# The first weight of each expert tile: fetched from HBM by SyncE instead of copied by VectorE

## The edit

Each tile's first weight (128 x 512, 256 KB) is fetched from HBM by a DMA that SyncE issues right behind the tile's load, after reading the tile's expert into a register and, from tile 4 on, waiting until TensorE has done the first product four tiles before. The resident copy `W1`, its load of 2 MB and the VectorE copy are taken out. TensorE waits for the fetch ahead of the first product, and for VectorE's copy of the second weight only ahead of the second.

```diff
@@ SBUF and semaphores
-        W1 = sb("W1", [P, E * FF])
-        w1_in, w2_in, b1_in, b2_in = sem("w1_in"), sem("w2_in"), sem("b1_in"), sem("b2_in")
+        w2_in, b1_in, b2_in = sem("w2_in"), sem("b1_in"), sem("b2_in")
+        w1_here = [sem(f"w1_here{n}") for n in range(4)]
+        w1_rows = exp_w1.rearrange("e d f -> (e d) f")
@@ SyncE, start of the kernel
-            sp.dma_start(W1[:, :].rearrange("d (e f) -> d e f", e=E), exp_w1.rearrange("e d f -> d e f")).then_inc(w1_in, 16)
@@ SyncE, load(turn, k)
                 sp.dma_start(tile_in[:, k, :], rows[bass.ds(r, P), :]).then_inc(loaded[k], 16)
+                w = sp.value_load(expert_of[0:1, bass.ds(i, 1)], min_val=0, max_val=(E - 1) * FF)
+                if later(i, 4):
+                    sp.wait_ge(hid_ps, 2 * i - 6)
+                sp.dma_start(w1_tile[:, k % 4, :], w1_rows[bass.ds(w // FC, D), :]).then_inc(w1_here[k % 4], 16)
@@ VectorE, before the tile loop and in weights(i, k)
-            dve.wait_ge(w1_in, 16)
...
-                V.tensor_copy(w1_tile[:, k % 4, :], W1[:, bass.ds(w, FF)])
                 V.tensor_copy(w2_tile[:, k % 4, :], W2[:, bass.ds(w, FC * D)]).then_inc(weights_ready, 1)
@@ TensorE, first_product and second_product
-            def first_product(i, k):
+            def first_product(i, turn, k):
                 if later(i, 2):
                     pe.wait_ge(hid_sb, i - 1)
-                pe.wait_ge(weights_ready, i + 1)
+                pe.wait_ge(w1_here[k % 4], 16 * (RING // 4 * turn + k // 4 + 1))
                 pe.wait_ge(tile_sb, i + 1)
...
             def second_product(i, k):
                 if later(i, 2):
                     pe.wait_ge(y_sum, i - 1)
+                pe.wait_ge(weights_ready, i + 1)
                 pe.wait_ge(hid_sb, i + 1)
@@ TensorE, step(turn, k)
-                    first_product(i - 1, (k - 1) % RING)
+                    first_product(i - 1, turn if k >= 1 else turn - 1, (k - 1) % RING)
```

## The program it belongs to

```python
h_flat = h.reshape(-1, D)                                  # 4096 tokens, D = 128
probs = jax.nn.softmax(h_flat @ router_w, axis=-1)         # E = 8
gates, idx = jax.lax.top_k(probs, TOPK)                    # TOPK = 2
gates = gates / gates.sum(-1, keepdims=True)
combine = jnp.zeros((N, E), h_flat.dtype).at[jnp.arange(N)[:, None], idx].add(gates)
hid = jax.nn.relu(jnp.einsum('nd,edf->nef', h_flat, exp_w1) + exp_b1)   # FF = 512
eout = jnp.einsum('nef,efd->ned', hid, exp_w2) + exp_b2
y = jnp.einsum('ned,ne->nd', eout, combine)
return x + y.reshape(x.shape)
```

## Baseline

| | |
|---|---|
| time, median of 3 runs | 272.22 us (271.1 to 272.56) |
| span of the profiled execution | 272.0 us |
| TensorE busy | 186.6 us, 69% |
| VectorE busy | 169.4 us, 62% |
| ScalarE busy | 136.1 us, 50% |
| GpSimd busy | 154.6 us, 57% |
| DMA, mean over the span | 103 GB/s |
| chain that ended last | TensorE 33%, GpSimd 20%, VectorE 19%, DMA 13% |

### Profiler output for the unedited kernel

The page is one execution under the profiler, slowest core; times in us unless marked ns, Lnnn a source line. Parts: engine busy times, 40 slices in busy tenths (PEclk is TensorE's granted clock), DMA queues, the critical chain, the costliest instruction groups (busy, mean ns, idle before and its releaser), DMA issues.

```text
span 272.0 us, 6162 instructions
## 1 busy us (share of the span) xinstructions
PE 186.6 (69%) x1351; PEld 171.4 (63%) x1351; DVE 169.4 (62%) x528; ACT 136.1 (50%) x409; POOL 154.6 (57%) x186
## 2 busy tenths in 40 slices
PE   0085451869510896799994998978999999993000
PEld 0041221869510895799994997867999999993000
DVE  0698999983496564366672475544767676650383
ACT  1067830231100375387782686555877878783000
POOL 1500007606777777777777777777777775465000
PEclk9998586555555599799996899999999999999555
DMA  5689600000112443432323223232333231110797
GB/s 159 204 267 334 165 0 1 0 2 29 50 49 70 108 100 91 115 93 64 79 58 94 77 69 77 74 73 79 107 98 97 78 98 41 40 35 6 259 365 301
DMA packets 24361, 27.93 MB, mean 103 GB/s; under 512 B 4948, under 2 KB 16503, under 8 KB 24338
## 3 DMA queue, kind: packets, MB, share of 16 engines
q1 hardware_dynamic: 19394, 18.99, 25.0%
q0 software_dynamic: 4352, 8.50, 9.4%
q10 hardware_dynamic: 592, 0.20, 0.3%
HBM read 16.12 MB, written 12.01 MB: 103 GB/s over the span
## 4 chain that ended last, share of the span: by engine, by line
PE 33%; POOL 20%; DVE 19%; DMA 13%; issue 8%; SPq 3%; ACT 2%; ACTq 0%; POOLq 0%; DVEq 0%
PE ps L876 14%; PE ps L885 12%; POOL rows L352 12%; POOL results L384 7%; PE ps L821 3%; DMA Q<-results 3%; DVE H L610 2%; DMA se<-in_L_cond_subj_emb_dram,idx 2%; DVE H L609 2%; DMA idx<-in_itok_B_dram 2%; DMA tile_in<-rows 2%; DMA rows<-H,place 2%; PE ps L868 2%; DVE Q L579 2%; DMA results<-y,tile_in 2%
## 5 line engine op out<-in xcount | busy, mean ns | idle before, releaser
L501 ACT ACTIVATE hid<-ps,B 128x128 f32<-128x128 f32 x284 | 81.9, 368 | 57.7 <-PE ps L876 57.5
L384 POOL DMA_INDIRECT results<-y,tile_in x71 | 73.1, 1030 | 27.9 <-issue 16.8
L352 POOL DMA_INDIRECT rows<-H,place x64 | 64.6, 1009 | 29.3 <-issue 16.5
L876 PE MATMUL ps<-hT,w_tile 128*128 128x128 f32 x568 | 80.1, 287 | 0.0
L885 PE MATMUL ps<-w_tile,hid 128*128 128x128 f32 x568 | 77.1, 280 | 0.1
L876 PEld LDWEIGHTS ps<-hT,w_tile 128*128 128x128 f32 x568 | 73.1, 201 | 1.1 <-issue 0.2
L885 PEld LDWEIGHTS ps<-w_tile,hid 128*128 128x128 f32 x568 | 71.2, 197 | 0.3 <-issue 0.3
L731 DVE COPY w_tile<-W 128x512 f32 x71 | 33.2, 468 | 33.6 <-issue 33.6
L756 DVE TENSOR_TENSOR y<-ps,B 128x128 f32<-128x128 f32 x71 | 20.6, 290 | 20.6 <-PE ps L885 16.4
L508 ACT ACTIVATE y<-y,tile_in 128x128 f32<-128x128 f32 x71 | 28.6, 403 | 5.8 <-issue 1.2
L868 PE MATMUL ps<-ident,tile_in 128*128 128x128 f32 x71 | 20.6, 291 | 15.6 <-DMA tile_in<-rows 15.5
(11 more groups left out here) (161 smaller groups left out, 136.0 us busy)
## 6 DMA issues: line engine op xcount, KB each, us to landing
tile_in<-rows SPq DMA_DIRECT2D x71, 65.0 KB, 1.9
X<-in_x_dram SPq DMA_DIRECT2D x4, 512.0 KB, 7.5
W<-in_L_cond_exp_w_dram SPq DMA_DIRECT2D x1, 2048.0 KB, 9.6
Z<-results SPq DMA_DIRECT2D x8, 256.0 KB, 5.7
Q<-results SPq DMA_DIRECT2D x8, 256.0 KB, 5.9
out_dram<-X SPq DMA_DIRECT2D x8, 256.0 KB, 5.9
results<-y,tile_in POOLq DMA_INDIRECT x71, 2.3
rows<-H,place POOLq DMA_INDIRECT x64, 2.4
```

Source lines behind the costliest of these rows:

```text
L352: pool.indirect_dma_start(out=rows[:, :], out_offset=bass.IndirectOffsetOnAxis(ap=place[:, k, t:t + 1], axis=0), in_=H[:, t, :], in_offset ...
L384: pool.indirect_dma_start(out=results[:, :], out_offset=bass.IndirectOffsetOnAxis(ap=tile_in[:, k, D + 1:D + 2].bitcast(i32), axis=0), in_ ...
L501: last = act.activation(hid[:, (k - 1) % 2, c, :], pHid[(k - 1) % 2][:, c // 2, c % 2, :], ACT.Relu, bias=B1[:, bass.ds(b + c, 1)])
L876: last = mm(pHid[k % 2][:, c // 2, c % 2, :], w1_tile[:, k % 4, c * P:(c + 1) * P], hT[:, k % 2, :], start=True, stop=True)
```

## On the chip

Run time went up by 7.8%.

| | before | changed |
|---|---|---|
| time, median | 272.12 us | 293.55 us |
| lowest to highest | 271.1 to 272.56 us | 291.91 to 294.48 us |
| span of the profiled execution | 272.0 us | 290.0 us (time 291.91 us) |

The ratio is 1.0777, with a 95% interval of 1.0732 to 1.0822: 21.4 us slower. In each execution of the changed kernel the time is about 2 us above the span. The profiled span of before is on the high side: 19 later executions of that kernel had spans of 268.8 to 270.8 us. So the two profiled spans lie only 18.0 us apart.

What follows compares the result with a forecast made beforehand. SyncE's issue chain was taken to bound the kernel: last fetch issued at about 262.7 us, about 3 us to land, last first product at 265.7, then 29.5 us behind it, giving 295 us, range 281 to 310.

Steps and rivals of the forecast that it cites:

- The pace of SyncE: Tile stage: two register loads and two DMAs a tile cost SyncE 2.36 us, more than TensorE's 1.9.
- The length of the chain: SyncE's issues from 86.5 us: 71 tiles (167.6 us) and eight filling stores (9.4), last fetch at about 262.7 us.
- The step from the last fetch to the last first product: Tile stage's end: the fetch lands in about 3 us, so the last first product starts at 265.7 us.
- The rest behind the last first product: From the start of the last first product to the kernel's end: the 29.5 us of before stay.
- The bytes: Tile stage: 256 KB more in 2.36 us, 109 GB/s on top of some 83, should not bind.
- The copy: VectorE's copy of the first weight, 468 ns on each of 71 tiles, 33.2 us: removal brings almost nothing.
- The strongest other way: Tile stage: second register load and DMA overlap the first, at most 1.9 us a tile, about 272 us; same: 0.05.

## Review

### Why the prediction was right

**The main cause.** The changed kernel is slower because SyncE has to do a second register load and a second DMA for each of 71 tiles. That makes 2.34 us a tile, more than the 1.88 us that TensorE needs. From its first tile load at 84.87 us to its last fetch at 259.32 SyncE waited for others for 0.2 us only, so it sets the pace. With the second register load and its address left out and every byte still fetched (from a fixed expert), the kernel took 271.88 us against 271.75 before; with a sixteenth of the bytes but all issues it still took 290.45; with one register load more a tile, 329.09.

**The pace of SyncE** was forecast at 2.36 us a tile, twice the 1.18 us at which SyncE issued tile loads and filling stores in the kernel before when nothing held it. It was 2.34 in the mean and 2.24 where no gap was longer than usual. The price could be read from the trace before the change because the new issue has the same form as the old: a register load, an address, a DMA. The Trainium skill, page "DMA: Bandwidth & Descriptors", section "Issuing engines are not separate DMA queues", says that the sequencer's time to initiate a DMA is usually small relative to the DMA itself. Each DMA instruction here is 0.33 us against 2.5 from issue to landing and agrees; but with the register load and the address in front of it an issue is 1.1 us, and two of them a tile bound this kernel.

**The length of the chain** was forecast from 86.5 to about 262.7 us: 71 tiles and eight filling stores, with the waits for sent rows and returned tiles no longer in the way. The terms themselves do not give 262.7: 86.5, 167.6 and 9.4 add up to 263.5, and to the last fetch, half a tile earlier, it is 262.3. The chain ran from 84.87 to 259.32, 174.5 us instead of 176.2. The waits for returned tiles, 38 of 36.7 us in all before, were gone, as forecast, and so were those for sent rows.

**The step from the last fetch to the last first product** was forecast as the landing of the fetch, 3 us. The first product did come 3.2 us behind the last fetch (262.54 less 259.32), but that is luck. The trace shows no wait of TensorE for a fetch, only for tile loads (23.5 us in all). The last of these in the chain was issued at 250.95 us, TensorE turned that tile at 254.67, and from then on it was busy at its own pace up to its last first product. So the overlap was wrong here and its size right.

**The rest behind the last first product** was put at 29.5 us, because the first product that the chain shows at 242.54 us before the change was taken for the last. It was the last but one: the last stood at 244.16 us, and 27.8 us followed it, 27.5 after the change. The forecast of 295 us was thus 2 us too long there, 1.6 from the earlier start and 1.7 from the chain; the span came out at 290.0. That the time in the comparison, 293.55, lies closer is partly luck: the sum was built on spans, and the time is some 2 us above the span. The profiled execution of the kernel before also had a longer span (272.0) than 19 later ones (268.8 to 270.8), and that of the changed kernel the shortest of four (290.0 to 292.3). The forecast rise was 23 us, the measured one 21.4.

The 1.6 us of the earlier start do not come from the loop: SyncE issued its first DMA behind the wait for the style weights and the subject rows at 13.31 us before, and at 11.72 us after, and in the kernel before that first DMA is itself the load of 2 MB. So the shift was there ahead of the first instruction that the change touches. With one trace of the kernel before it cannot be shown that this is only the spread between executions; its long span points that way.

**The bytes** were forecast not to bind, at 109 GB/s on top of 83 (256 KB of 1024 bytes in 2.36 us are 111). In the window from 200 to 230 us it was 169 GB/s in all, and with every fetch from a fixed expert 213 GB/s passed without any loss against the kernel before. The bytes are not quite free: beside a slow SyncE they are worth about 3 of the 21.4 us, with tile loads landing in 2.5 us instead of the 1.8 with a sixteenth of the bytes.

**The copy** was forecast to bring almost nothing when taken out. With the copy and the load of 2 MB left out and nothing fetched, the kernel was 0.9 us faster (270.86).

**The strongest other way**, that a tile would cost SyncE at most 1.9 us and the time stay at 272, came true only where the second register load was left out: 1.57 us a tile, 271.88 us. Its arithmetic was right, its condition was not met: the second register load started only behind the first DMA instruction, and its 0.54 us came on top.

### What to carry to other kernels

An engine without a line in the table of busy times can still be the pacemaker: take the distance between its issues where nothing holds it, multiply it by the issues a tile, and compare it with the pace of the busiest engine. A move of work from an engine with slack to a DMA was not free here though bandwidth was left; it needs room on the engine that issues, and the read of an address into a register cost more (0.54 us) than the DMA instruction (0.33). Match a forecast step by step: a gap of the right size, as the 3.2 us here, can have another cause. Count matmuls in a window rather than busy time to see a stage slow down.

### What the runs showed of the hardware

- A `value_load` with bounds on SyncE took 0.54 us (1.68 less 1.14 us between issues, with and without a third one), and one more a tile moved the end by 0.50 us a tile. The TENSOR_LOAD instruction in it took 0.28 us (at least 0.264), its register operations 0.15, its assertion 0.02, and the rest is gaps. The Trainium skill, page "DMA: Bandwidth & Descriptors", section "Latency and other measured facts", gives a floor of about 600 ns for `tensor_load`. The instruction of that name took under half of it here, and the measurement decides; only the whole `value_load` comes near.
- A fetch from a fixed address followed the issue before it after 0.39 us; with a `value_load` and a computed address it took 1.14.
- DMAs with 213 GB/s and a busy share of 0.78 lengthened a tile's landing from 1.9 (before the change) to 3.0 us. The kernel took 271.88 us so, against 271.75 before and 270.86 without copy and fetches, with tile loads ahead of need and four buffers for the fetched weight.
